# A fixed issue order for each of the sixteen steps of a round, moved parts of two stages, and one-hot vectors in bfloat16

**Profiler page.** One profiled execution on the slowest core, in us unless ns is written; L12 is line 12 of the kernel. 1 busy time (PEld: TensorE's weight loads), 2 busy tenths in 40 slices (PEclk: granted clock), 3 DMA queues, 4 the chain that ended last, 5 costly groups with the idle time before them and its releaser, 6 DMA issues.

```text
span 2227.1 us, 57416 instructions
## 1 busy us (share of the span) xinstructions
PE 1828.3 (82%) x15478; PEld 1355.9 (61%) x15478; DVE 1578.0 (71%) x5038; ACT 1481.7 (67%) x6061; POOL 1185.5 (53%) x1995
## 2 busy tenths in 40 slices
PE   2579999898998999998999999899988628777870
PEld 2356666666666666665666666666666317777870
DVE  1367888888888888887888888888888424444443
ACT  0488888888888888887888888888887102222220
POOL 3333555555555555555555555555533326777771
PEclk9698999999999999999999998989999658878775
DMA  7853544445544555544444554444301165445446
GB/s 100 95 62 82 89 80 77 77 78 85 89 78 81 99 93 80 85 77 77 77 77 82 87 84 77 83 79 84 72 35 34 36 57 132 125 124 128 124 97 173
DMA packets 240084, 192.36 MB, mean 86 GB/s; under 512 B 89151, under 2 KB 220368, under 8 KB 239840
## 3 DMA queue, kind: packets, MB, share of 16 engines
q1 hardware_dynamic: 180576, 149.24, 40.1%
q10 hardware_dynamic: 42624, 27.05, 5.0%
q0 software_dynamic: 16640, 13.13, 2.6%
HBM read 170.41 MB, written 21.08 MB: 86 GB/s over the span
## 4 chain that ended last, share of the span: by engine, by line
PE 38%; DVE 21%; ACT 17%; issue 11%; DMA 6%; ACTq 3%; SPq 3%; POOL 1%; POOLq 0%; DVEq 0%
ACT e L992 6%; PE ps_o L727 4%; ACT p L1002 4%; DVE us L1205 3%; PE ps_b L914 3%; PE ps_t L713 3%; DVE nmax L1209 3%; ACTq L1115 2%; DVE p L1227 2%; PE ps_o L627 2%; PE ps_s L703 2%; ACT us L943 2%; ACT pt L943 2%; DVE hid L1300 2%; PE ps_s L704 1%
## 5 line engine op out<-in xcount | busy, mean ns | idle before, releaser
L498 POOL TENSOR_SCALAR_AFFINE_SELECT e<-e 98x196 f32<-98x196 f32 x512 | 192.8, 377 | 514.2 <-ACT e L992 509.1
L992 ACT ACTIVATE e<-ps_s,nmax 98x196 f32<-98x196 f32 x1024 | 444.4, 465 | 32.7 <-DVE nmax L1209 31.4
L1002 ACT ACTIVATE p<-e,rins 98x98 f32<-98x98 f32 (+1 forms) x1024 | 442.9, 467 | 6.9 <-POOL e L498 6.9
L1209 DVE TENSOR_REDUCE nmax<-ps_s 98x2 f32<-98x392 f32 x512 | 287.1, 561 | 172.1 <-PE ps_s L704 168.7
L506 POOL DMA_INDIRECT rows_scratch<-rows,posi x256 | 257.1, 1004 | 112.8 <-issue 106.4
L585 POOL DMA_INDIRECT y_scratch<-yo,dst x264 | 256.6, 972 | 100.0 <-issue 58.3
L943 ACT ACTIVATE pt<-ps_t 98x294 f32<-98x294 f32 x512 | 235.7, 460 | 102.7 <-PE ps_t L713 101.0
L532 POOL COPY xpx<-xin 112x196 f32<-112x196 f32 x512 | 270.4, 571 | 48.5 <-DMA xin<-in_x 48.5
L703 PE MATMUL ps_s<-xh_a,us 128*98 128x196 f16 x1024 | 232.5, 265 | 60.4 <-DVE us L1205 60.2
L1108 ACT ACTIVATE hT<-ps_b 128x128 f32<-128x128 f32 x264 | 73.2, 277 | 294.8 <-PE ps_b L914 198.0
L1227 DVE TENSOR_TENSOR p<-p,rins 98x294 f32<-98x294 f32 x512 | 256.3, 501 | 5.7
(11 more groups left out here) (254 smaller groups left out, 4813.7 us busy)
## 6 DMA issues: line engine op xcount, KB each, us to landing
gates_b<-gate_scratch SPq DMA_DIRECT2D x128, 392.0 KB, 5.5
xin<-in_x SPq DMA_DIRECT2D x192, 196.0 KB, 10.1
xin<-in_x SPq DMA_DIRECT2D x192, 189.0 KB, 11.1
wt<-in_E1W ACTq DMA_DIRECT2D x264, 96.0 KB
xr<-rows_scratch SPq DMA_DIRECT2D x264, 33.0 KB
raw<-y_scratch SPq DMA_DIRECT2D x32, 196.0 KB
y_scratch<-yo,dst POOLq DMA_INDIRECT x264
rows_scratch<-rows,posi POOLq DMA_INDIRECT x256
```

The source lines that it names most:

```text
L992: last = act.activation(e1[k % NA][:, b, :], ps_s[k % 2][0:LB, L * b:L * b + L], ACT.Exp, bias=nmax[k % NA][:, b:b + 1], accum_out=sums[k ...
L1002: last = act.activation(p2[k % NA][:, LB * b:LB * b + LB * (b + 1)], e1[k % NA][:, b, 0:LB * (b + 1)], ACT.Exp, scale=rins[k % NA][:, 0, b ...
L1209: dve.tensor_reduce(nmax[k % NA][:], ps_s[k % 2][0:LB, 0:2 * L].rearrange("p (b m) -> p b m", b=2), AX, ALU.max, negate=True).then_inc(max ...
```

**Old kernel.**

| what | value |
|---|---|
| time, median of 3 runs | 2224.59 us (2224.51 to 2229.19) |
| the profiled execution, its own time | 2228.88 us |
| its span in the trace | 2227.1 us |
| PE busy | 1828.3 us (82%) |
| DVE busy | 1578.0 us (71%) |
| ACT busy | 1481.7 us (67%) |
| POOL (GpSimd) busy | 1185.5 us (53%) |

**Reference program.**

```python
h = _L0_tok_ref(x, L0_tok_W, L0_tok_b)                       # patch embedding, 196 tokens of 64 values per image
h = h + _L0_attn_ref(_layernorm(h), Wq, Wk, Wv, Wo)           # 8 heads
h = h + _L0_ffn_ref(_layernorm(h), Wg, bg, bias, W1, b1, W2, b2)   # 8 experts, top 2
h = h + _L1_attn_ref(_layernorm(h), q_weight)
h = h + _L1_ffn_ref(_layernorm(h), Wr, br, W1, b1, W2, b2)    # 64 experts, top 2
...
scores = einsum('bhld,bhmd->bhlm', q, k) * E ** (-0.5)
attn = softmax(scores)
attn = softmax(where(causal, attn, -1e9))
out = einsum('bhlm,bhmd->bhld', attn, v)
...
topk_logits, topk_idx = top_k(logits, TOP_K)                  # both mixtures choose so
gates = softmax(topk_logits, axis=1)
```

**Change tried.** Each engine's order becomes a tuple of sixteen strings, one for each step, in which the same letters stand in other places. A number in PARTS_B or PARTS_C is a part of the stage and -1 an empty slot; some parts go to another slot of their step, and some move by a step. The moments of the sixteen pieces in which GpSimd lays the pixels out (PX_AT) shift by up to two steps. The one-hot vectors, the indices that they are made from and the ramp that they are compared with become bfloat16 tiles; the ramp for it is a new tile, made once. The products with the gates and the ranks stay float32.

```diff
--- before.py
+++ after.py
@@ -18,9 +18,9 @@
 B2ROW = 96
 
 
-ORD_PE = "SVbDUNBCdPEcT"
-ORD_ACT = "etuxHbhNvcCdBD"
-ORD_DVE = "mrNubcCsdBD"
+ORD_PE = ("SVbDPBTEdNCUc", "SbUVNCBDPTEdc", "SVbBNPTEDdCcU", "SUVbCNDBTPEdc", "SVDbBPTNEdCcU", "SVbUCNDPTEBdc", "SVbBDPETdCNcU", "SVUCbNBDPTEdc", "SBVbTDPdENCcU", "SVbCUNBPEDTdc", "SVbBTPDdECNcU", "SUVbNDdBPTECc", "SVbDBPETdNCcU", "SNVUbCDBPTEdc", "SVBbDPTEdNCcU", "SVbUCdNDBTPEc")
+ORD_ACT = ("tuevcxCHBbDhNd", "etudvxbhCHNBDc", "etcuvxHCbBNDhd", "duetvxCNhbcBHD", "etuxvCcHbBhNDd", "uevtdxCbNhBHDc", "uetxvCcHbBhNDd", "uetdvxChHNcbBD", "teuvxCHbBchNDd", "uedtxbCNvhBHDc", "etuxvcCHbBhNDd", "uevtdbxHChBNDc", "etuvxCcHhBbNDd", "uvetdxCNbhBHDc", "etuxvHcbCBhNDd", "uedtvxCBhbNDHc")
+ORD_DVE = ("murbsDBNdCc", "rudmcsBbDNC", "murbBsdNcDC", "rumscdBbDNC", "murdbBNcDCs", "ruscmdBbDNC", "ubrmsdcBNDC", "rumsdBcDNbC", "murbBsdNcCD", "rumscbdBDNC", "mursBbdNcDC", "rcumsdBbDNC", "BmurbdCNscD", "umcrsdBbDNC", "murscCdNbBD", "rumcBdsbCDN")
 
 
 class Chain:
@@ -65,7 +65,7 @@
     ROW = E + 2
     FAR = 2.0 ** 20
     SC_V, SC_0, SC_R = 64.0, 256.0, 16.0
-    assert E == 64 and LB <= 128 and HID == 128 and L % 2 == 0 and 2 * T < FAR and X1 * CAP < 2 ** 24
+    assert E == 64 and LB <= 128 and HID == 128 and L % 2 == 0 and 2 * T < FAR and X1 <= 256 and X1 * CAP < 2 ** 24
 
     with ExitStack() as ctx:
         def sb(name, shape, dt=F32):
@@ -169,12 +169,13 @@
         lg = sb("lg", [LB, 4, X1])
         mx8 = sb("mx8", [LB, 4, 8])
         ix8 = sb("ix8", [LB, 4, 8], U32)
-        ixf = sb("ixf", [LB, 8])
+        ixf = sb("ixf", [LB, 8], BF16)
         dif = sb("dif", [LB, 4])
         edif = sb("edif", [LB, 4])
         eone = sb("eone", [LB, 4])
         gates = sb("gates", [LB, 4, 2])
-        onehot = sb("onehot", [LB, 8, X1])
+        onehot = sb("onehot", [LB, 8, X1], BF16)
+        iota16 = sb("iota16", [LB, X1], BF16)
         weighed = sb("weighed", [LB, 8, X1])
         comb = sb("comb", [LB, 4, X0])
         combT = sb("combT", [X0, 2 * L])
@@ -256,10 +257,10 @@
 
         B_FROM, C_FROM, SCATTER_FROM, EMB_FROM = 21, 39, 55, -27
         LN_AT = (-8, -7, -5)
-        PX_WIDE, PX_AT = 1, (-31, -31, -31, -31, -30, -30, -30, -30, -28, -28, -28, -28, -27, -27, -27, -27)
+        PX_WIDE, PX_AT = 1, (-31, -31, -31, -31, -31, -30, -29, -29, -27, -27, -27, -27, -27, -26, -26, -25)
         PX_EACH = HP // (2 * PX_WIDE)
-        PARTS_B = [(0,), (1,), (-1, 2), (6, 5), (7, 8), (9, 10), (), (13, 12), (-1, 60, 14), (15, 61), (16, 62), (-1, 63, 17), (18, 64), (19, 65), (20, 66), (21, 67)]
-        PARTS_C = [(22,), (-1, -1, 24), (-1, 26), (29, 30), (31,), (32,), (-1, -1, 33), (-1, 35, 34), (36,), (38,), (-1, 41), (51, 52), (46, 44, 45), (54, 47), (55,), (48, 49)]
+        PARTS_B = [(0,), (1,), (-1, -1, 2), (6, 7, 5), (-1, 8), (9, 10), (), (13, -1, 12), (-1, -1, 14), (-1, 15, 60), (16, 61), (17, 63, 62), (18, -1, 64), (19, -1, 65), (20, 66), (-1, 67, 21)]
+        PARTS_C = [(-1, -1, 22), (24,), (-1, 26), (-1, 29, 30), (-1, -1, 31), (-1, -1, 32), (-1, -1, 33), (-1, 34, 35), (-1, 36), (-1, 38), (41,), (-1, 51, 52), (44, 46, 45), (-1, 47, 54), (-1, -1, 55), (49, -1, 48)]
         assert len(PARTS_B) <= SUB and len(PARTS_C) <= SUB
 
         PREP = 11
@@ -855,7 +856,7 @@
                 last["v"] = stands(4 * r + 1, 4 * NPAIR) if begun else None
                 last["t"] = stands(SUB * r - 3, SUB * NPAIR) if begun else None
                 for k in range(SUB):
-                    for op in ORD_PE:
+                    for op in ORD_PE[k]:
                         first, to = {"S": (-1, 14), "U": (-3, 11), "V": (-1, 2), "T": (3, 18), "P": (4, 19), "E": (EMB_FROM, EMB_FROM + 14), "N": (LN_AT[0], LN_AT[2])}.get(
                             op, (B_FROM, B_FROM + len(PARTS_B) - 1) if op in "bcd" else (C_FROM, C_FROM + len(PARTS_C) - 1))
                         x = due(r, parity, k, first, to)
@@ -1068,7 +1069,7 @@
 
             def round_(r, parity):
                 for k in range(SUB):
-                    for op in ORD_ACT:
+                    for op in ORD_ACT[k]:
                         first, to = {"e": (0, 15), "x": (1, 16), "u": (-2, 12), "v": (-1, 2), "t": (4, 19), "h": (-12, -12), "H": (19, 19), "N": (LN_AT[0], LN_AT[1])}.get(
                             op, (B_FROM, B_FROM + len(PARTS_B) - 1) if op in "bcd" else (C_FROM, C_FROM + len(PARTS_C) - 1))
                         x = due(r, parity, k, first, to)
@@ -1152,6 +1153,7 @@
         def _(dve):
 
             dve.wait_ge(consts, CONSTS)
+            dve.tensor_copy(iota16[:], iota_i[0:LB, 0:X1])
             dve.tensor_copy(iota[:], iota_i[:]).then_inc(prep, 1)
             dve.wait_ge(w_misc, 16 * 14)
             dve.tensor_copy(iota_p[:], iota_p_i[:]).then_inc(prep, 1)
@@ -1242,7 +1244,7 @@
                 K.wait()
                 K.add(dve.tensor_copy(ixf[:].rearrange("p (c o) -> p c o", o=2), ix8[:, :, 0:2]))
                 K.wait()
-                K.add(dve.tensor_tensor(onehot[:, :, 0:X], iota[0:LB, 0:X].unsqueeze(1).to_broadcast([LB, 8, X]),
+                K.add(dve.tensor_tensor(onehot[:, :, 0:X], iota16[:, 0:X].unsqueeze(1).to_broadcast([LB, 8, X]),
                                         ixf[:].unsqueeze(2).to_broadcast([LB, 8, X]), ALU.is_equal))
                 K.wait()
 
@@ -1363,7 +1365,7 @@
 
             def round_(r, parity):
                 for k in range(SUB):
-                    for op in ORD_DVE:
+                    for op in ORD_DVE[k]:
                         first, to = {"m": (-1, 14), "r": (0, 17), "s": (2, 17), "u": (-2, 12), "N": (LN_AT[2], LN_AT[2])}.get(
                             op, (B_FROM, B_FROM + len(PARTS_B) - 1) if op in "bcd" else (C_FROM, C_FROM + len(PARTS_C) - 1))
                         x = due(r, parity, k, first, to)
```

**Forecast.** No engine was taken as full: three in-order lists waiting for one another left PE idle 4.6 us a round. 2224.6 - 38 (new orders) - 5 (bfloat16 tiles) gave about 2182 us, range 2130 to 2236.

**After the run.** Run time went up by 3.8%.

| what | before | after |
|---|---|---|
| median time | 2225.2 us | 2309.97 us |
| lowest to highest | 2224.51 to 2229.19 us | 2307.28 to 2311.22 us |
| span of the profiled execution | 2227.1 us | 2307.1 us |

The change makes the kernel slower: 1.0376 times the time before, with a 95% interval of 1.0358 to 1.0393, or 84.8 us.

The account below looks back on a forecast made before the run.

Parts of the forecast that it names:

- The gain of 1.2 us a round from the idle time: In the 32 rounds, new orders give back about 1.2 us of PE's idle time each, saving about 38 us.
- 4.6 us of PE idle time a round: PE's idle time per round from in-order lists waiting for one another; 4.6 x 32 = 147 us is reordering's ceiling.
- The bfloat16 tiles: On DVE, two operations halve, about 0.5 us a round, perhaps a third on the path: 0.2 us, 5 us in all.
- The wide one-hot comparison: DVE's one-hot comparison at the wide shape, taken as about 0.6 us, was to halve with bfloat16 tiles.
- The sum of the two choices: DVE operation of 0.425 us, was to halve with bfloat16 tiles.
- the product with the ranks: DVE operation of 0.693 us, keeps float32 in two operands and should stay.
- The way to the other side: PE's list stops for late DVE or ACT input, clock suffers: 0.6 us a round more, 2244 us; slower chance 0.21.

**Why the prediction was wrong.**

**Main cause.** The change drew the routing to the 8 experts into one step. In step 8 PE now asks for the logits ahead of work that needs nothing of them, and ACT for the exponential of their difference ahead of the first layernorm's square, a step earlier than before. Both hang on stage B's layernorm, which VectorE ends 1.93 us after PE's spread (median of the 32 rounds; 1.95 us before). PE has only 0.5 to 0.6 us of work listed in between; it stood for 1.34 to 1.41 us in 26 of the 32 rounds and for 0.8 to 2.15 us in the others, and then ACT for 2.7 us a round. With both moved back the changed kernel took 2254.8 instead of 2310 us, 65% of the loss; with both put into the old kernel, the transposes of two steps moved along, it took 2311.8 instead of 2225.5 us.

**The gain of 1.2 us a round from the idle time did not come.** This is the step that failed. The prediction read 4.6 us of PE idle time a round as a store from which new orders would draw, and did not follow the parts that the table moved to see what each needs and how long ago that was issued. The round grew by about 2.4 us instead (76.8 us over the 32). In the three rounds below PE's idle time, the length less its busy time, is 5.6 and 5.9 us where the clock was full, 1.0 to 1.3 us more than 4.6 us. In the third, at 0.91, it is 4.1 us, since the same work takes 3.4 to 3.8 us longer there; averaged over 22 rounds it is 4.0 us a round, and was 4.5 us before, so PE's idle time does not show the stall. DVE and ACT were idle for 49 us longer each in the 1560 us compared. Whether another order could use the idle time of before was not tried.

**The bfloat16 tiles were mis-sized.** Halving two operations was to save 0.5 us of DVE a round. The wide one-hot comparison was taken for about 0.6 us, which is near the median over both shapes (584 ns); the wide one alone takes 692 ns, and it stayed there. The sum of the two choices went from 425 to 291 ns and the product with the ranks from 693 to 678 ns: 0.15 us a round in all. The Trainium skill, "VectorE: DVE Perf Modes", section "What auto-detection actually checks", asks for 16-bit tensors of step 1 throughout for the faster two-source mode. The traces agree: the comparison repeats each index along its innermost dimension, a step of 0, the product keeps float32, and only the sum, 16-bit with step 1, gained much.

**The way to the other side was named rightly and priced too low.** It was that PE stops for a DVE or ACT input that comes later than its place supposes, and that the clock pays too: 0.6 us a round, 2244 us, and 0.21 as the chance of slower. The wait at the logits alone was about 1.4 us in most rounds, and half clock followed 23 of the 32 waits. Two rounds of the changed kernel with no half clock, and one with it between them, show what the clock adds (columns: bounds, length, PE, weight loads, DVE, ACT, POOL, clock, DMA share, GB/s):

```profile
618.58:670.96 52.38, 46.76 (x427) 32.22 (x425) 44.06 (x132) 44.17 (x183) 29.55 (x53) 1.00 0.47 82
885.90:940.58 54.68, 50.57 (x427) 35.90 (x426) 44.09 (x131) 44.06 (x183) 29.89 (x53) 0.91 0.49 78
1160.84:1213.85 53.01, 47.15 (x427) 32.43 (x426) 44.17 (x131) 44.17 (x183) 29.50 (x53) 1.00 0.50 81
```

Even at full clock they last 52.4 and 53.0 us, against 50.7 to 51.5 us of most rounds before, at clocks of 0.93 to 0.97; the round at 0.91 takes 1.7 to 2.3 us more. It is among the longest: by the starts of the scores the changed kernel's rounds at 0.90 or 0.91 last 53.5 to 54.9 us. So the order loses time by itself, and the clock adds to it.

**What stays open.** With both ends of the routing moved back the changed kernel is still 1.2% (30 us) above the one before. Steps 3 to 5 and 7 are longer by 1.3 us together and other steps shorter, and which letters do that was not tried; nor were the bfloat16 tiles, the moved GpSimd pieces or the other moved parts tried alone. The waits give one lead: with both moved back PE waits for the 64-expert routing, in steps 3 and 4, 1.3 us a round against 0.8 us before (rows: waiting instruction, what ended the wait, us in total, times, longest; from 900 to 1264 us).

```profile
PE ps_c L828 <- DVE dif L1237: 4.0, 6, 0.7
PE ps_c L845 <- DVE chosen L1338: 3.7, 6, 0.6
PE ps_c L827 <- DVE dif L1235: 2.2, 7, 0.3
PE ps_c L844 <- DVE chosen L1336: 3.1, 7, 0.4
```

The first two rows are of the changed kernel with both moved back, the others of the kernel before. ACT's new wait for the value projections, 2.6 us a round, stands in steps 15, 1 and 2, whose lengths hardly changed in sum. PE's lists put back alone gave back 8 us, DVE's 19 us and ACT's none.

**What to carry to other kernels.**

When parts of a pipeline with in-order lists are moved, follow for each moved part what it needs, when that was issued, and what stands behind it in the list: here PE asked for the logits about 0.6 us after it had issued the spread, VectorE needed 1.9 us for what lies between, and independent work stood behind them in the list, so PE stopped in every round. A wait that is taken from one engine may only pass to the next in the chain, here from PE to ACT, so both ends have to be relaxed before a move is judged. Idle time of the fullest engine is a ceiling for what a new order can give, and no estimate of it.

**What was not expected of the hardware.**

With the logits alone early in the old kernel, PE waited 1.4 us a round for the layernorm (9.5 us in 7 waits), yet in the profiled execution the clock was hardly lowered, and less than in the kernel before (0.94 in the same stretch):

```profile
PE ps_b L749 <- DVE xl_b L1266: 9.5, 7, 1.5
...
300.00:1600.00 1300.00, 1137.30 (x10700) 817.62 (x10699) 1118.84 (x3291) 1110.55 (x4570) 741.62 (x1339) 0.99 0.50 82
```

Only 4 of its 32 waits were followed by half clock, against 23 of 32 in the changed kernel, where most waits were as long. This execution took 2235.9 us, 10 us more than the kernel before; the other three, at lower mean clocks, took 2241 to 2249 us. Its rounds lasted about 51.2 us at full clock, and those before mostly 50.7 to 51.5 us at 0.93 to 0.97. So a higher granted clock did not shorten the rounds by itself, and one wait of that length does not always bring the lower level; what decides it was not found.
